# A second expert mixture by routed rows, with the ends of both mixtures moved into the stages behind them

**Profiler page.** The page is one execution under the profiler, slowest core; times in us unless marked ns, Lnnn a source line. Parts: engine busy times, 40 slices in busy tenths (PEclk is TensorE's granted clock), DMA queues, the critical chain, the costliest instruction groups (busy, mean ns, idle before and its releaser), DMA issues. The chain is left out here.

```text
span 3560.5 us, 50511 instructions
## 1 busy us (share of the span) xinstructions
PE 2787.6 (78%) x18743; PEld 1426.8 (40%) x18743; DVE 2293.5 (64%) x4572; ACT 1569.9 (44%) x2902; POOL 942.0 (26%) x984
## 2 busy tenths in 40 slices
PE   3999978776888955648067777776999995999986
PEld 1333324443444434538022222222667673333334
DVE  4888867865676725542468888888233335888854
ACT  1778751112555611104054444443343431777751
POOL 3222114332221002220535555556000002111001
PEclk9999997776999966659577878788999996999998
DMA  3111100002112110009310000000000001111000
GB/s 109 24 36 37 20 1 1 0 1 36 35 33 41 26 35 7 9 14 319 92 50 0 0 1 0 0 0 0 1 1 1 1 1 31 27 37 36 20 3 22
DMA packets 94277, 98.93 MB, mean 28 GB/s; under 512 B 13520, under 2 KB 86608, under 8 KB 93008
## 3 DMA queue, kind: packets, MB, share of 16 engines
q1 hardware_dynamic: 83296, 88.55, 9.8%
q0 software_dynamic: 2048, 4.20, 0.4%
q10 hardware_dynamic: 8688, 2.96, 0.3%
HBM read 45.72 MB, written 11.53 MB: 16 GB/s over the span
## 5 line engine op out<-in xcount | busy, mean ns | idle before, releaser
L408 DVE TENSOR_REDUCE a_mx<-banks 128x1 f32<-128x512 f32 (+3 forms) x1536 | 881.7, 617 | 257.7 <-PE banks L668 124.7
L541 ACT ACTIVATE a_prob<-banks 128x512 f32<-128x512 f32 (+3 forms) x1536 | 773.3, 545 | 370.8 <-PE banks L701 151.2
L691 PE MATMUL banks<-a_Qs,a_Ks 64*128 64x512 bf16 (+3 forms) x1536 | 509.7, 366 | 49.0 <-ACT a_prob L541 41.8
L668 PE MATMUL banks<-a_Ks,a_Qs 63*128 63x512 bf16 (+3 forms) x1536 | 499.5, 373 | 31.1 <-DVE a_mx L408 17.8
L719 PE MATMUL banks<-a_prob,a_vaug 128*32 128x256 f32 (+2 forms) x5632 | 445.9, 389 | 0.7 <-ACT a_prob L541 0.5
L1859 PE MATMUL banks<-m_hc,kc 128*128 128x512 f32 x512 | 337.1, 757 | 108.3 <-POOL m_hc L1737 88.7
L1737 POOL TENSOR_TENSOR m_hc<-m_h,m_cs 128x512 f32<-128x512 f32 x256 | 330.6, 1307 | 280.0 <-DVE m_h L1667 279.9
L1667 DVE TENSOR_TENSOR_SCAN m_h<-banks,m_u 128x512 f32<-128x512 f32 x256 | 301.4, 1208 | 0.0
L1782 ACT ACTIVATE banks<-m_dt,acoef 128x512 f32<-128x512 f32 x256 | 175.8, 690 | 281.9 <-DVE m_h L1667 281.7
L668 PEld LDWEIGHTS banks<-a_Ks,a_Qs 63*128 63x128 bf16 x1536 | 126.3, 95 | 387.2 <-DVE a_mx L408 201.1
L1081 ACT ACTIVATE c_room<-banks 128x512 f32<-128x512 f32 x256 | 152.1, 597 | 271.9 <-PE banks L1048 271.8
(11 more groups left out here) (361 smaller groups left out, 4483.6 us busy)
## 6 DMA issues: line engine op xcount, KB each, us to landing
sp_wbuf<-in_w1e SPq DMA_DIRECT2D x39, 578.0 KB, 4.3
a_Ks<-a_parts SPq DMA_DIRECT2D x288, 64.0 KB
a_Qs<-a_parts SPq DMA_DIRECT2D x288, 64.0 KB
w_d<-in_pd SPq DMA_DIRECT2D x4, 1024.0 KB, 10.0
a_Qs<-a_negm ACTq DMA_DIRECT2D x192, 2.0 KB
sp_yb<-rows_in SPq DMA_DIRECT2D x39, 64.0 KB, 4.6
rows_out<-sp_ob ACTq DMA_DIRECT2D x39, 64.0 KB, 4.5
w_a<-in_pa SPq DMA_DIRECT2D x2, 1024.0 KB, 5.9
```

The costliest lines, as they stand in the source:

```text
L408: dve.tensor_reduce(mx[:, g % 2, col:col + 1], M[:, k % 3, 0:keys[j]], AX.X, ALU.max).then_inc(S("max_read"), 1)
L541: act.activation(prob[:, n % 8, first_query[kt]:T], Sc[:, n % 2, first_query[kt]:T], ACT.Exp, scale=scale).then_inc(S("exped"), 1)
L668: i = pe.matmul(M[:, k % 3, 0:keys[j]], Qs[lo:lo + LAST, b % 4, pair, j * P:(j + 1) * P], Ks[lo:lo + LAST, b % 4, pair, 0:keys[j]], start= ...
L691: i = pe.matmul(Sc[:, n % 2, q0:T], Ks[lo:lo + HALF, b % 4, pair, kt * P:(kt + 1) * P], Qs[lo:lo + HALF, b % 4, pair, q0:T], start=True, s ...
```

**Timings so far.**

| what | before |
|---|---|
| median time of 3 runs | 3563.17 us |
| profiled execution, its own time | 3562.59 us |
| its span in the trace | 3560.5 us |
| TensorE busy, of the span | 2787.6 us, 78% |
| VectorE busy | 2293.5 us, 64% |
| ScalarE busy | 1569.9 us, 44% |
| GpSimd busy | 942.0 us, 26% |
| mean DMA rate | 28 GB/s |

**Computes.**

```python
def _moe(x, Wg, W1, b1, W2, b2):            # in _L1_ffn_ref
    idx = jnp.argmax(xf @ Wg.T, axis=-1)
    for e in range(E):
        m = (idx == e)[:, None].astype(xf.dtype)
        h = jax.nn.relu(xf @ W1[e] + b1[e])
        out = out + m * (h @ W2[e] + b2[e])
...
z = _layer_norm(y + _moe(y, Wg, W1, b1, W2, b2), g2, be2)

def _L2_ffn_ref(x, gate_w, expert_bias, w_up, w_down):
    weights = jax.nn.softmax(jnp.einsum('bsh,eh->bse', x, gate_w) + expert_bias, axis=-1)
    top_w, top_i = jax.lax.top_k(weights, K)                     # K = 2
    top_w = top_w / (jnp.sum(top_w, axis=-1, keepdims=True) + GATE_EPS)
    sparse_w = jnp.sum(jax.nn.one_hot(top_i, E, dtype=weights.dtype) * top_w[..., None], axis=-2)
    for e in range(E):
        h = jax.nn.gelu(jnp.einsum('bsh,ih->bsi', x, w_up[e]), approximate=False)
        out = out + sparse_w[..., e:e + 1] * jnp.einsum('bsi,hi->bsh', h, w_down[e])
    ...                                                          # layer norm of out
    return out + x
```

**Change tried.** The second mixture sends each row to its two experts: a new stage norms, ranks and counts all batches and scatters two copies of each row, then 71 blocks of 128 rows run through the function of the first mixture's blocks, now shared. A row in DRAM is 129 words; the last names the place in rows_back to which its result goes, and GpSimd scatters each block's results there, where ScalarE's queue stored whole blocks. The block buffers are 8 deep, where they were 6. The gather, the norm and the store that ended the first mixture are gone; the scan's stage loads the results, the held rows and x, and does the sum and norm ahead of each batch. The third attention likewise loads both results of each row, weighs, sums and norms them and adds x.

```diff
 REG = B * T + P
-ROWS = E8 * REG + P
-NBLK = (B * T + E8 * (P - 1)) // P
-WCOLS = 2 * FF + NF + C
+BLOCKS_1 = (B * T + E8 * (P - 1)) // P
+BLOCKS_2 = (2 * B * T + E8 * (P - 1)) // P
+ROWS = E8 * REG + BLOCKS_2 * P
+ROW = C + 1
+BACK = 2 * B * T
...
+                def mixed_at(b):
+                    return begin(0) - 14.0 + 7.0 * b
+
+                def vector_mixed(dve):
+
+                    link = links["vector"]
+                    for b in range(B):
+                        g, other = mixed_in[:, 0, b % 4], mixed_in[:, 1, b % 4]
+                        yield mixed_at(b) + 1.5
+                        dve.wait_ge(S("first_weighed"), b + 1)
+                        for j in range(NT):
+                            i = dve.scalar_tensor_tensor(g[:, j, :], other[:, j, :], mixed[1][:, b, 1, j:j + 1], g[:, j, :],
+                                                         ALU.mult, ALU.add)
+                        link(dve, i)
+                        for j in range(NT):
+                            i = dve.bn_stats(stats2[:, b % 2, j, :], g[:, j, :])
+                        link(dve, i)
+                        for j in range(NT):
+                            i = dve.bn_aggr(mom2[:, b % 2, j, :], stats2[:, b % 2, j, :])
+                        i.then_inc(S("mixed_moments"), 1)
+                        yield mixed_at(b) + 6.0
+                        dve.wait_ge(S("mixed_rstd"), b + 1)
+                        for j in range(NT):
+                            i = dve.tensor_scalar(g[:, j, :], g[:, j, :], mom2[:, b % 2, j, 0:1], small2[:, b % 2, 1, j:j + 1],
+                                                  ALU.subtract, ALU.mult)
+                        link(dve, i)
+                        dve.tensor_tensor(xres[:, b], xres[:, b], g, ALU.add).then_inc(S("x_ready"), 1)
+
+                def gpsimd_mixed(gp):
+                    for b in range(B):
+                        yield mixed_at(b) + 4.5
+                        gp.wait_ge(S("mixed_moments"), b + 1)
+                        if b >= 2:
+                            gp.wait_ge(S("x_ready"), b - 1)
+                        links["gpsimd"](gp, gp.tensor_scalar(small2[:, b % 2, 0], mom2[:, b % 2, :, 1], EPS, None, ALU.add))
+                        gp.tensor_tensor(small2[:, b % 2, 1], small2[:, b % 2, 0], mhalf[:, :],
+                                         ALU.pow).then_inc(S("mixed_rstd"), 1)
...
+                def scalar_mixed(act):
+                    for b in range(B):
+                        yield mixed_at(b)
+                        act.wait_ge(S("mixed_loaded_%d" % b), 32)
+                        for j in range(NT):
+                            i = act.activation(mixed_in[:, 0, b % 4, j, :], mixed_in[:, 0, b % 4, j, :], ACT.Identity,
+                                               scale=mixed[1][:, b, 0, j:j + 1])
+                        i.then_inc(S("first_weighed"), 1)
+
+                def sync_mixed(sp):
+                    for b in range(B):
+                        yield begin(0) - 15.0 + 0.1 * b if b < 4 else mixed_at(b - 4) + 8.0
+                        if b >= 4:
+                            sp.wait_ge(S("x_ready"), b - 3)
+                        for k in range(2):
+                            sp.dma_start(mixed_in[:, k, b % 4], mixed[0][:, k, b]).then_inc(S("mixed_loaded_%d" % b), 16)
...
+        def blocks_all(tag, blocks, func, w_rows, run, bias):
+
+
...
+                RING = 8
+                wbuf, yb, yT = room("wbuf", [P, RING, columns]), room("yb", [P, RING, ROW]), room("yT", [P, 3, P])
...
+                    for j in range(blocks):
+                        yield at(j) - 12.0
+                        if j == 0:
+                            sp.wait_ge(S("starts"), 1)
+                        if j >= RING:
+                            wait_back(sp, j - RING)
...
-                def scalar_back(act):
-                    for j in range(NBLK):
-                        yield at(j) + 9.5
-                        act.wait_ge(S("evicted"), j + 1)
-                        act.dma_start(rows_out[j * P:(j + 1) * P, :], ob[:, j % 4, :]).then_inc(S("back_%d" % (j % 4)), 16)
+                        sp.dma_start(yb[:, j % RING, :], rows_in[bass.ds(r0, P), :]).then_inc(S("loaded_%d" % (j % RING)), 16)
+
+                def gpsimd_back(gp):
+                    for j in range(blocks):
+                        yield at(j) + 9.0
+                        gp.wait_ge(S("evicted"), j + 1)
+                        place = bass.IndirectOffsetOnAxis(ap=yb[:, j % RING, C:ROW].bitcast(I32), axis=0)
+                        back[j % 4].add(gp.indirect_dma_start(rows_back, place, ob[:, j % 4, :], None))
+                    for j in range(blocks - 4, blocks):
+                        wait_back(gp, j)
...
+                        if not bias:
+                            act.activation(hb[:, j % 3, :], U[:, j % 3, :], func).then_inc(S("acted"), 1)
+                            continue
...
-                def gpsimd_gather(gp):
-                    yield tail(0)
-                    gp.wait_ge(S("slots_out"), 1)
-                    for i in range(4):
-                        gp.wait_ge(S("back_%d" % i), 16 * len(range(i, NBLK, 4)))
-                    for n in range(B):
-                        yield tail(n)
-                        for j in range(NT):
-                            at_row = bass.IndirectOffsetOnAxis(ap=slots_out[:, n * NT + j:n * NT + j + 1], axis=0)
-                            gp.indirect_dma_start(got[:, n, j, :], None, rows_out, at_row).then_inc(gathered[n], 16)
...
+                def vector_ends(dve):
+
+                    for b in range(B):
+                        g = back_in[:, b]
+                        yield 1.0 + 7.0 * b
+                        dve.wait_ge(S("end_loaded_%d" % b), 48)
+                        link(dve, dve.tensor_tensor(g, g, hold_in[:, b], ALU.add))
+                        for j in range(NT):
+                            i = dve.bn_stats(stats1[:, b % 2, j, :], g[:, j, :])
+                        link(dve, i)
+                        for j in range(NT):
+                            i = dve.bn_aggr(mom1[:, b % 2, j, :], stats1[:, b % 2, j, :])
+                        i.then_inc(S("end_moments"), 1)
+                        yield 1.0 + 7.0 * b + 5.0
+                        dve.wait_ge(S("end_rstd"), b + 1)
+                        for j in range(NT):
+                            i = dve.tensor_scalar(g[:, j, :], g[:, j, :], mom1[:, b % 2, j, 0:1], small1[:, b % 2, 1, j:j + 1],
+                                                  ALU.subtract, ALU.mult)
+                        link(dve, i)
+                        link(dve, dve.tensor_tensor(g, g, rep(wc("g2")), ALU.mult))
+                        dve.wait_ge(S("end_based"), b + 1)
+                        dve.tensor_tensor(xres[:, b], g, xres[:, b], ALU.add).then_inc(S("x_ready"), 1)
...
-        def moe2(st, wc, tag):
...
+        def route_all(xres, w, weights, run):
...
+                def begin(b):
+                    return 13.0 * b
...
+                def gpsimd_batch(gp, b):
+                    t, r = begin(b), b % 2
+                    veps, rstd, shift, minus = (small[:, r, i] for i in range(4))
+                    yield t + 2.0
+                    gp.wait_ge(S("moments"), b + 1)
+                    if b >= 2:
+                        gp.wait_ge(S("normed"), b - 1)
+                    gp.tensor_scalar(veps, mom[:, r, :, 1], EPS, None, ALU.add).then_inc(S("norm_step"), 1)
+                    gp.wait_ge(S("norm_step"), 3 * b + 1)
+                    gp.tensor_tensor(rstd, veps, mhalf[:, :], ALU.pow).then_inc(S("norm_step"), 1)
+                    gp.wait_ge(S("norm_step"), 3 * b + 2)
+                    gp.tensor_tensor(shift, mom[:, r, :, 0], rstd, ALU.mult).then_inc(S("norm_step"), 1)
+                    gp.wait_ge(S("norm_step"), 3 * b + 3)
+                    gp.tensor_scalar(minus, shift, -1.0, None, ALU.mult).then_inc(S("scaled"), 1)
+                    yield t + 6.0
+                    gp.wait_ge(S("normed"), b + 1)
+                    gp.tensor_tensor(xres[:, b], xres[:, b], ydat[:, 0, b, :, 0:C], ALU.add).then_inc(S("based"), 1)
+                    yield t + 22.0
+                    gp.wait_ge(S("slotted"), b + 1)
+                    gp.wait_ge(S("copied"), b + 1)
+                    gp.wait_ge(S("numbered"), 1)
+                    for k in range(2):
+                        for j in range(NT):
+                            place = bass.IndirectOffsetOnAxis(ap=slots[:, b, k, j:j + 1], axis=0)
+                            scattered.add(gp.indirect_dma_start(rows_in, place, ydat[:, k, b, j, :], None))
...
-            mamba_all(xres, wc, wc("convr"), acoef, x2_b, (w_d, pd))
-
-            with ExitStack() as inner:
-                buffers(inner, "c_", False)
-
-                def plan_m(st):
-                    for b in range(st.index, B, 2):
-                        st.buf["x"] = xres[:, b]
```

(126 more changed lines are left out.)

384 lines of the change are left out of this document (222 added, 162 removed).

**Forecast.** Each place has its own bound: TensorE for the dense mixture, GpSimd for routing, the first mixture's pace for blocks, VectorE for mixing. -154 - 62 + 22 = -194 us gives 3369 us, 8 times in 10 between 3310 and 3450.

**Outcome.** New time over old: 0.9626, so faster.

The changed kernel takes 3426.97 us (median of 4 runs, 3422.93 to 3429.29) beside 3560.21 us for the kernel before, timed with it: the ratio is 0.9626, with a 95% interval of 0.9608 to 0.9644. That is 133 us less; 3369 us was forecast, 194 us less, and the measured time lies inside the stated range.

What follows compares the result with a forecast made beforehand.

Steps and rivals of the forecast that it cites:

- the dense second mixture goes: Second mixture: the dense stage, bounded by TensorE and put at 484 us with head and end, disappears.
- routing, bounded by GpSimd: New stage routing 8192 rows: GpSimd's scatters, 11 us a batch, some 14.5 with norm and residual add; 140 us with fill.
- 71 blocks with their start and end: Second mixture's new blocks: 71 x 2.0 = 142 us, plus some 28 us of barrier, start addresses, first loads and last scatter.
- longer front of the third attention: Mixing and norm ahead of the third attention: about 20 us, VectorE doing some 5 us a batch early there.
- gather tail and store of the first mixture go: End of the first mixture: the gather tail, 1694.7 to 1754.3 us, and the store behind it go, -62 us.
- ends of the first mixture ahead of the scan: In front of the scan: the first mixture's ends, moved there, cost about 22 us back.
- the first mixture's 39 blocks: First mixture's blocks: read at 2.0 us each before the change; the forecast's sum has no term for them.
- That the dense mixture goes and 154 us net remain behind the scan: Behind the scan: the dense mixture's 484 us become 330 us of routing, blocks and mixing, -154 us.
- 2.0 us a block: Second mixture's 71 blocks: same nine groups of TensorE work, slightly less weight data, so the first mixture's earlier pace of 2.0 us.
- The way to slower, scatters that are not overlapped at 5.5 us a block: Both mixtures' 110 blocks: scatters land late, 1.0 us issue plus 4.5 landing; +385 us, 3754 us; slower given 0.04.
- The first mixture, 40 us: First mixture's part of the gain: its gather tail goes, -62 us, and its ends before the scan cost 22 us back.

**Why the forecast had the side right and the gain too large.**

The main cause of the gain is that the second mixture works on 71 blocks of 128 rows, two experts a row, where it worked on all 8 experts for every row (256 blocks of such work). TensorE was the full engine there, 99.61 of 100 us at clock 1.00, and it has 304 us less to do in the whole kernel. With the second mixture changed alone the kernel took 3456.15 us against 3559.74, 103.6 us of the 133; the first mixture's part brings the rest, 29.2 us by the medians and 20 to 21 between the same events of the traces.

Point by point, measured between the same two events in both traces:

| step of the forecast | forecast | measured |
|---|---|---|
| the dense second mixture goes | -484 us | -481 us |
| routing, bounded by GpSimd | 140 us | 131 us, 15.1 us a batch (14.5 forecast) |
| 71 blocks with their start and end | 170 us | 187 us |
| longer front of the third attention | 20 us | 57 us |
| gather tail and store of the first mixture go | -62 us | -62.8 us |
| ends of the first mixture ahead of the scan | 22 us | 33.6 us |
| the first mixture's 39 blocks | no change | 8.4 us (84.3 against 75.9) |

(Dense mixture: 495.2 us from the last scan's start at 2475.0 to the third attention's first instruction at 2970.2, less the 13.8 us that the scan's stage still takes behind its last scan in the changed kernel. Routing: first instruction at 2458.5, last scatter issued by 2589.6 us. Blocks: from there to the first load of the mixing at 2776.6. Front: from that load to the first maximum at 2872.8 us, 96.2 us, against 38.8 from 2970.2 to 3009.0 before. Tail: from the last eviction to the scan stage's first load, 15.8 us against 78.6. Ends: from that load to the first scan, 80.8 us against 47.2.)

- **That the dense mixture goes and 154 us net remain behind the scan**: the direction and the sizes of the old stage and of the routing held; 106 us remained. The step that failed is the size of the third attention's front (the time ahead of its first maximum of scores), where both results of each row are now weighed, summed, normed and added to x, the mixing: "about 20 us, since VectorE must do some 5 us a batch early there". At that rate eight batches are 40 us already, and the forecast gave no reason for counting half of them. The trace shows where the 57 us are: the mixing's operations keep VectorE busy for 40.9 us ahead of the first maximum, it waits another 10.7 us among them for GpSimd's part of the norm, and its first operation behind the last eviction comes 6.8 us later than with the mixing left out; that is 58 us together. In the program each engine's instructions stand in one fixed order, and all eight batches stand in it ahead of the first maximum; GpSimd waits 51.5 us for VectorE's moments there, and TensorE 91.6 us for the rows that GpSimd norms. With the mixing left out the kernel took 3369.90 us and the front was 57.1 us shorter; with the same mixing planned batch by batch instead of for all eight at the start the front was 39.8 us shorter, but the steady part 22.1 us longer, 3413.80 us in all. So most of the front was made by the order, but not all of it could have been had for nothing: in the steady part each mixing delays the maxima for which TensorE waits.
- **2.0 us a block**: 2.13 were measured, 2.22 in the first mixture, and 2.00 before. TensorE's work and the bytes were counted rightly; what was overlooked is that the weight buffer is no longer freed by the eviction but by the landing of the scatter 8 blocks back, as row and weight buffers share one ring. With weights freed by the eviction, and the rows in a ring of their own, 14 deep, blocks ran at 1.88 us in the second mixture, TensorE and the DMA engines both full, and the kernel took 3399.62 us. The late release cost 27 us between the medians; whether the weights or the rows were late was not parted. The first mixture's blocks, which the forecast left as they were, paid 8.4 us by it too.
- **The way to slower, scatters that are not overlapped at 5.5 us a block**: did not come. GpSimd spends 0.96 us on a block's scatter, beside TensorE's work. The 4.5 us of landing in that sum were those of ScalarE's direct stores; how long a block's scatter takes to land, the traces do not show. What the landing cost came through the buffers, a quarter of a microsecond a block.
- **The first mixture, 40 us**: the last scan starts 30.3 us earlier, and a third of that may be chance. The tail's 62 us went as forecast; the ends ahead of the scan cost 33.6 us instead of 22 and the blocks 8.4 us more, which leaves 20.8. The other 9.8 us were there before the first eviction, where executions of the same code lie up to 10.6 us apart. The ends are late by the same oversight as at the attention: the sums and norms of all eight batches stand ahead of the first scan, from 1711.6 to 1765.1 us. That their order is the whole of these 11.6 us was not tried; it is argued from the trace.

Together the forecast missed 37 us at the attention, 17 in the second mixture's blocks, 12 ahead of the scan, 8 in the first mixture's blocks and 3 in the old stage; routing gave 9 back and the tail 1. That is 67 us, and the traces, with those 9.8 us on the other side, fall short of the forecast by 58 (136.2 us instead of 194); the medians fall short by 61.

**What to carry to other kernels.**

Work moved into the stage behind it is free only where the engine that takes it has gaps and where its fixed order puts it behind what the next stage waits for first: look up which instruction of the next stage starts its steady part, and count what lies ahead of it. When an operation at the end of a ring of buffers gets slower to land, ask which buffers its landing now frees, and split the ring where only one of them needs the wait. A stage that an engine fills to 99% is the place where less work counts in full, but the price of choosing the work (here 131 us of routing) has to be taken from the engine that does the choosing.

**What the runs showed of the hardware that was not expected.**

VectorE's small operations were stretched by GpSimd ahead of the scan and ahead of the third attention. Four TENSOR_SCALARs of 128x128 took 1.11 us where GpSimd was idle (at 2820.9 us), and 4.42 us where GpSimd cleared a tile; the changed kernel's timeline of the two engines:

```profile
2831.76 4.42 DVE L507 TENSOR_SCALAR a_mixed_in<-a_mixed_in,a_mom,a_small 128x128 f32<-128x128 f32 x4 [1.48 <-POOL a_small L519]
2832.25 1.80 POOL L548 MEMSET a_vaug<- 128x2048 f32 x1
2834.10 0.24 POOL L549 MEMSET a_vaug<- 128x64 f32 x1
2834.18 1.86 POOL L548 MEMSET a_vaug<- 128x2048 f32 x1
```

VectorE ends right behind the clearing, at 2836.2 us. Over the eight batches these operations took 14.7 us ahead of the first maximum; eight times 1.11 would be 8.9, so an estimated 5.8 us of the longer front are this stretching. The Trainium skill, "SBUF — State Buffer", section "Who interferes with whom", says that such a VectorE operation and GpSimd share a pair of ports, and that the one issued later is blocked for the other's whole instruction; the trace agrees, single TENSOR_SCALARs taking up to 2362 ns against a median of 343. Ahead of the scan the same four take 2.06 us beside GpSimd's addition of 1.25 us. The scatters on GpSimd did not suffer: in the second mixture's blocks each took 956 to 962 ns, while VectorE there copied from PSUM.
